# Joining 32-row inverses to 64 rows on TensorE, so that a gated delta rule is solved in two blocks instead of four

## The chip, the cores and the metric

One Trainium2 chip, one program on its eight NeuronCores, with no exchange between them. The time is that of the slowest core, in microseconds (us), the median of several executions.

## The reference

Two layers in sequence, each followed by a layer norm. The second is a local-attention network and isn't touched. The first is a delta rule with a decay, for each batch row, 8 heads and 8 modes per head, with a 64x64 state for each:

```
for t in range(1024):
    S = S * exp(g[t])                        # decay
    dv = (v[t] - k[t] @ S) * beta[t]         # delta: what the state already says of k is taken off
    S = S + outer(k[t], dv)
    y[t] = q[t] @ S
o = sum over modes of mode_w * y;  out = (o * sigmoid(x @ Wg)) @ Wo
```

## The kernel before, in words

Each core takes one batch row; it runs the recurrence over the tokens and keeps 640 of the 1024 positions. Time is cut into chunks of C = 128 tokens. A **round** is one chunk for one group of four heads (the four *lanes* b, 8 modes i each, so 32 systems); there are 2 groups of 8 chunks, 16 rounds. In the first three chunks of a group no output is needed (light rounds 0 to 2 and 8 to 10); the other ten are *full*: they also work out the output from the queries.

In a round the token-by-token recurrence becomes a triangular system (I - A) u = w of 128 rows for every lane and mode. A is a product of keys times decays (`decayed_products` writes it, transposed, to `am`). w is made of the values less what the state gives for the keys: TensorE multiplies keys with the state into PSUM (`with_state`), ScalarE copies that to `w_`, and `less_state` multiplies it in place by a gate and adds the values, on VectorE in full rounds, on GpSimd in light ones.

The system is solved in four blocks of Q = 32 rows. The inverse of each 32-row diagonal block is formed by VectorE, one round ahead: `take_blocks` transposes the diagonal blocks so that each of the 128 partitions holds one 32x32 system; `invert_rows` forms rows 1 to 15 of both 16-row halves at once, by a product and a sum for each row; `finish_inverses` joins the two halves to 32 rows with four products and four sums over partition-wide tensors, and transposes the result to `invt`. The solve then alternates between three engines: `times_inverse(k)` (TensorE, 32 f32 matmuls over a 32x32 tile), `copy_u(k)` (ScalarE, one copy for each lane), `less_earlier(k)` (TensorE, 32 matmuls of the earlier u with `am`), `add_earlier(k)` (VectorE, one addition for each lane), and again.

Every f32 matmul shows as two instructions in the profile, each with a weight load.

The order is written out by hand in one list of periods for each engine. In a period, m is the round that is solved, n the next one (its decays, its A and its inverses are made), n2 the one after (its projections, norms and rotations). Each engine runs its list strictly in order, with semaphore waits. VectorE's list in a period is: `less_state(m)` if full, `decayed_products(n)`, `take_blocks(n)`, the three `add_earlier(m)` with `invert_rows(n)` between them, u times a gate (L1248), rows 13 to 15, in full rounds a sum over modes (L1258), and `finish_inverses(n)`. TensorE's is: state products of m, `log_decays(n)`, `keys_with_keys(n)`, the solve of m (which waits for `invt`), the state's update, the outputs of m, `keys_with_queries(n)` and `turn_keys(n)`. The products of n with keys and queries use two PSUM rooms `pf[0]` and `pf[1]` by turns for the four lanes; `take_room` makes TensorE wait until the room's last reader is done. In full rounds the key-query products are copied by ScalarE (`copy_kq`) and multiplied by the decays on GpSimd (L1130).

## Time and profile before

| | us |
|---|---|
| median of 3 executions | 1940.47 (1936.64 to 1949.56) |
| profiled execution, slowest core, first to last instruction | 1935.8 |
| spans of the eight cores | 1923.3 to 1935.8 |
| mean granted TensorE clock of the cores | 0.754 to 0.760 |
| delta stage in it, round 0's solve to the last output | about 209 to 1628 |
| the six light periods | 246 + 241 |
| the nine full periods, without the last | 486 + 390 |

Each timed number is an execution as a whole; the profiled one gives its span on the slowest core, 4.7 us under the median of the executions. A granted clock of 1.0 is 2.4 GHz, 0.5 is 1.2 GHz; a value between the two is a stretch with both.

### The profile page before, as it was taken

To read this page: it belongs to the slowest core of one execution; us is meant where nothing else is said; L and a number is where in the kernel's file an instruction comes from. 1 tells how busy PE (TensorE), PEld (TensorE's weight loads), DVE (VectorE), ACT (ScalarE), POOL (GpSimd) and SP (SyncE) were. 2 spreads that over 40 slices of the span, in tenths; PEclk is the share of its full clock that TensorE was granted. 3 is DMA by queue.
4 is the path that set the end of the run, shared out by engine and by line. 5 is a ranking of instruction groups with operands and counts; after the bars stand their busy time and mean duration, and the time that the engine had idled before them with its cause. 6 is when DMAs were issued, how large, how long until landed. Compare 5 with 4: busy or idle time off the path is not lost. (4 is left out here: it accounts for less than half of the span.)

```text
span 1935.8 us, 33747 instructions; the slowest of 8 cores (1923.3 to 1935.8 us)
## 1 busy us (share of the span) xinstructions
PE 1580.1 (82%) x13962; PEld 1398.0 (72%) x13962; DVE 1389.9 (72%) x1568; ACT 693.1 (36%) x1429; POOL 994.8 (51%) x677
## 2 busy tenths in 40 slices
PE   0346689898989898989998998989898987687685
PEld 0224679796979797968888796979797976376474
DVE  7747785969597969695875969796969772554553
ACT  1353142433343333332342434333333222454462
POOL 5316062839384938471553748493938342620521
PEclk9766585867697868675785868786869577898797
DMA  1030000000000000100000000000000002300000
GB/s 33 19 104 5 1 4 1 4 3 3 1 7 2 7 15 7 63 10 1 7 4 1 4 3 3 2 7 2 7 2 5 2 4 69 94 1 1 0 1 8
DMA packets 19161, 24.98 MB, mean 13 GB/s; under 512 B 4528, under 2 KB 15322, under 8 KB 18498
## 3 DMA queue, kind: packets, MB, share of 16 engines
q1 hardware_dynamic: 18146, 22.49, 3.7%
q8 instruction: 113, 1.85, 0.4%
q10 hardware_dynamic: 864, 0.33, 0.1%
q14 instruction: 38, 0.31, 0.1%
HBM read 15.67 MB, written 7.14 MB: 12 GB/s over the span
## 5 line engine op out<-in xcount | busy, mean ns | idle before, releaser
L827 PE MATMUL ps_main<-delta_w,delta_invt 32*32 32x64 f32 x4096 | 368.6, 271 | 10.7 <-DVE delta_w L563 9.2
L994 ACT ACTIVATE delta_u<-ps_main 32x512 f32<-32x512 f32 x256 | 150.7, 589 | 627.7 <-PE ps_main L827 627.7
L827 PEld LDWEIGHTS ps_main<-delta_w,delta_invt 32*32 32x32 f32 x4096 | 354.5, 154 | 19.7 <-issue 18.9
L1218 DVE TENSOR_TENSOR delta_w<-delta_w,ps_main 32x512 f32<-32x512 f32 x192 | 129.8, 686 | 277.8 <-PE ps_main L810 277.0
L810 PE MATMUL ps_main<-delta_u,delta_am 32*32 32x64 f32 (+2 forms) x3072 | 316.3, 299 | 0.0
L810 PEld LDWEIGHTS ps_main<-delta_u,delta_am 32*32 32x32 f32 (+2 forms) x3072 | 306.1, 165 | 13.3 <-issue 13.1
L1073 POOL TENSOR_TENSOR delta_rotated<-delta_xqk,cs 128x1024 f32<-128x1024 f32 x104 | 286.4, 2754 | 16.7 <-ACT delta_xqk L950 11.3
L1062 POOL TENSOR_SCALAR delta_rn<-delta_ss 128x2 f32<-128x2 f32 (+1 forms) x64 | 22.1, 345 | 463.7 <-ACT delta_sq L926 460.8
L770 PE MATMUL ps_front<-delta_kr 64*128 64x128 f32 x1024 | 104.4, 372 | 120.8 <-DVE delta_am L1152 115.7
L1130 POOL TENSOR_TENSOR delta_qm<-delta_qm,delta_decay 128x1024 f32<-128x1024 f32 x40 | 147.2, 3709 | 82.9 <-ACT delta_qm L967 82.8
L770 PEld LDWEIGHTS ps_front<-delta_kr 64*128 64x128 f32 x1024 | 94.0, 274 | 126.8 <-DVE delta_am L1152 121.6
L1171 DVE TENSOR_TENSOR delta_terms<-delta_blk,delta_inv 128x2 f32<-128x2 f32 (+14 forms) x240 | 137.5, 573 | 7.7
L1162 DVE STREAM_TRANSPOSE delta_blk<-delta_am 32x1024 f32<-32x1024 f32 x64 | 124.0, 1937 | 2.0
L1076 POOL TENSOR_TENSOR delta_kr<-delta_rotated 128x512 f32<-128x512 f32 x64 | 122.4, 1913 | 5.0
L1152 DVE SCALAR_TENSOR_TENSOR delta_am<-ps_front,delta_decay 128x1024 f32<-128x1024 f32 x64 | 77.0, 1222 | 41.6 <-PE ps_front L770 41.1
L561 DVE TENSOR_TENSOR delta_w<-delta_w,delta_gates 128x512 f32<-128x512 f32 x40 | 98.5, 2462 | 0.0
L1189 DVE TENSOR_TENSOR delta_qs<-delta_inv,delta_blk 128x2048 f32<-128x2048 f32 x16 | 90.1, 5630 | 0.0
L961 ACT ACTIVATE delta_decay<-ps_front 128x1024 f32<-128x1024 f32 x64 | 65.4, 1029 | 53.7 <-PE ps_front L759 53.6
L1175 DVE TENSOR_REDUCE delta_inv<-delta_terms 128x2 f32<-128x2 f32 (+14 forms) x240 | 78.2, 326 | 8.2
L902 PE MATMUL ps_main<-delta_w,delta_qm 128*128 128x128 f32 x640 | 80.1, 279 | 0.0
L1125 POOL TENSOR_TENSOR delta_w<-delta_u,modew 128x512 f32<-128x512 f32 x40 | 47.1, 1206 | 60.4 <-ACT delta_u L994 60.4
L902 PEld LDWEIGHTS ps_main<-delta_w,delta_qm 128*128 128x128 f32 x640 | 75.9, 195 | 1.1
(287 smaller groups left out, 3026.9 us busy)
## 6 DMA issues: line engine op xcount, KB each, us to landing
scratch_cs_s<-setup_turns SPq DMA_DIRECT2D x1, 2048.0 KB, 12.3
cs<-scratch_cs_s SPq DMA_DIRECT2D x1, 2048.0 KB, 7.8
kept_wqkv<-in_wqkv SPq DMA_DIRECT2D x2, 768.0 KB
wh<-in_Wh SPq DMA_DIRECT2D x2, 640.0 KB, 8.3
scratch_rows_s<-setup_rows SPq DMA_DIRECT2D x2, 640.0 KB
delta_rows<-scratch_rows_s SPq DMA_DIRECT2D x16, 80.0 KB
scratch_o_s<-delta_inter SPq DMA_DIRECT2D x10, 128.0 KB, 1.7
scratch_gate_s<-setup_gate SPq DMA_DIRECT2D x2, 512.0 KB, 4.4
```

The source lines that it names most:

```text
L561: ops.tensor_tensor(w_[b][:], w_[b][:], over(gate[:, b, 0:M], DV), ALU.mult).then_inc(q["ks_scaled"], 1)
L770: mm = nc.tensor.matmul(pfm[b][:, place(i), :], keys[own, i // 2, :], right[own, i // 2, :], start=True, stop=True)
L810: mm = nc.tensor.matmul(pmv[b][rows_k, i, :], am[m.r % 2][b][0:k * Q, place(i), rows_k], u_[b][0:k * Q, i, :], start=True, stop=True)
L827: mm = nc.tensor.matmul(pmv[b][rows_k, i, :], invt[rows_k, :, b * M + place(i)], w_[b][rows_k, i, :], start=True, stop=True)
L902: nc.tensor.matmul(pm[b][:, 0:2 * DV], qm[b][:, place(i), :], twice(w_[b][:, i, :]), start=(i == 0), stop=False)
L994: nc.scalar.activation(u_[b][rows_k], pmv[b][rows_k], ACT.Copy).then_inc(u_copied[k], 1)
L1073: nc.gpsimd.tensor_tensor(rotated[:], x, cs[:, :, b], ALU.mult).then_inc(q["rot_product"], 1)
L1076: nc.gpsimd.tensor_tensor(dst, rotated[:, 0], rotated[:, 1], ALU.add).then_inc(done, 1)
L1130: nc.gpsimd.tensor_tensor(qm[b][:], qm[b][:], decay[b][:], ALU.mult).then_inc(q["qm_ready"], 1)
L1162: nc.vector.transpose(blk[rows_k].rearrange("p t s -> p (t s)"), am4[n.r % 2][rows_k, :, :, rows_k].rearrange("p b m t -> p t (b m)"))\
L1171: nc.vector.tensor_tensor(prod, blk_diag[:, :, i, 0:i].unsqueeze(2).broadcast_to([P, 2, i, i]), inv_diag[:, :, 0:i, 0:i].rearrange("p g j ...
L1218: nc.vector.tensor_tensor(w_[b][rows_k], w_[b][rows_k], pmv[b][rows_k], ALU.add).then_inc(r_ready[k - 1], 1)
```

## The change

`finish_inverses` and `invert_rows` keep the inverse transposed in its lane, so that their products read it in order; a small copy of one 16x16 block (`t22`) is new. A second transpose writes the inverse in its other orientation over `blk` (`invn`).

At the start of the solve of m, `blocks_across` multiplies the off-diagonal 32x32 block of each 64-row block with the inverse above it (64 matmuls of 32x32 with 32 columns, which go by turns to two separate tiles of the array and two PSUM banks), ScalarE copies the result (`copy_across`), `join_blocks` multiplies by the inverse below (64 more), and `copy_joined` writes the result into `am`, where `place_inverses` has put the 32-row inverses. All of this stands ahead of `keys_with_keys(n)` on TensorE, and takes PSUM room 1. The solve then has two steps of R = 64 rows, with 64x64 tiles.

`less_state` multiplies by the gate in place in PSUM, always on VectorE, and adds the values on the way to `w_`; the ScalarE copy is gone. The queries' products are multiplied by the decays by VectorE from PSUM (`decayed_queries`), at the end of its list; `copy_kq` and the GpSimd product are gone, and a room is given back when `qm_ready` rises.

```diff
@@ -552,15 +554,14 @@
-def less_state(nc, eng, q, m, w_, v_, gate):
-    ops = nc.vector if m.full else nc.gpsimd
-    eng.wait_ge(q["v_copied"], nth(m.r, L - 1))
+def less_state(nc, dve, q, m, w_, pmv, v_, gate):
+    dve.wait_ge(q["v_copied"], nth(m.r, L - 1))
...
-        eng.wait_ge(q["ks_copied"], nth(m.k, b))
-        ops.tensor_tensor(w_[b][:], w_[b][:], over(gate[:, b, 0:M], DV), ALU.mult).then_inc(q["ks_scaled"], 1)
-        eng.wait_ge(q["ks_scaled"], nth(m.k, b))
-        ops.tensor_tensor(w_[b][:], w_[b][:], times(v_[m.r % 2][:, b, :], M), ALU.add).then_inc(q["w_ready"], 1)
+        dve.wait_ge(q["ks_ps"], nth(m.k, b))
+        nc.vector.tensor_tensor(pmv[b], pmv[b], over(gate[:, b, 0:M], DV), ALU.mult).then_inc(q["ks_scaled"], 1)
+        dve.wait_ge(q["ks_scaled"], nth(m.k, b))
+        nc.vector.tensor_tensor(w_[b][:], pmv[b], times(v_[m.r % 2][:, b, :], M), ALU.add).then_inc(q["w_ready"], 1)
@@ -612,6 +613,8 @@
...
+        invn = blk_room[:, 0:Q * Q].rearrange("p (s u) -> p s u", u=L * M)
+        across = terms[:].rearrange("p (u s) -> p u s", s=Q)
@@ -801,18 +804,45 @@
...
+            def blocks_across(m):
+                pe.wait_ge(q["invt_ready"], m.r + 1)
+                take_room(1, q["across_copied"], 2 * (m.r + 1))
+                for half in range(2):
+                    for j in range(L * M // 2):
+                        for pair in range(2):
+                            up, low = slice(2 * pair * Q, (2 * pair + 1) * Q), slice((2 * pair + 1) * Q, (2 * pair + 2) * Q)
+                            u = (pair + half) % 2 * (L * M // 2) + j
+                            mm = nc.tensor.matmul(pf[1][low, u * Q:(u + 1) * Q], am4[m.r % 2][up, u // M, u % M, low],
+                                                  invn[up, :, u], start=True, stop=True)
+                mm.then_inc(q["across_ps"], 1)
+            def join_blocks(m):
+                take_room(1, q["joined_copied"], 2 * (m.r + 1))
+                for half in range(2):
+                    for j in range(L * M // 2):
+                        for pair in range(2):
+                            up, low = slice(2 * pair * Q, (2 * pair + 1) * Q), slice((2 * pair + 1) * Q, (2 * pair + 2) * Q)
+                            u = (pair + half) % 2 * (L * M // 2) + j
+                            mm = nc.tensor.matmul(pf[1][up, u * Q:(u + 1) * Q], across[low, u, :], invt[low, :, u],
+                                                  start=True, stop=True)
+                mm.then_inc(q["joined_ps"], 1)
...
-                rows_k = slice(k * Q, (k + 1) * Q)
+                rows_k = slice(k * R, (k + 1) * R)
...
-                        mm = nc.tensor.matmul(pmv[b][rows_k, i, :], am[m.r % 2][b][0:k * Q, place(i), rows_k],
-                                              u_[b][0:k * Q, i, :], start=True, stop=True)
+                        mm = nc.tensor.matmul(pmv[b][rows_k, i, :], am[m.r % 2][b][0:k * R, place(i), rows_k],
+                                              u_[b][0:k * R, i, :], start=True, stop=True)
...
-                rows_k = slice(k * Q, (k + 1) * Q)
+                rows_k = slice(k * R, (k + 1) * R)
+                if k == 0:
+                    wait_apart(pe, q["joined_copied"], 2 * (m.r + 1), apart)
@@ -824,7 +854,7 @@
...
-                        mm = nc.tensor.matmul(pmv[b][rows_k, i, :], invt[rows_k, :, b * M + place(i)],
+                        mm = nc.tensor.matmul(pmv[b][rows_k, i, :], am[m.r % 2][b][rows_k, place(i), rows_k],
@@ -849,35 +879,29 @@
...
-                        pe.wait_ge(q["ks_copied"], nth(m.k, b))
+                        pe.wait_ge(q["w_ready"], nth(m.r, b))
...
+                blocks_across(m)
...
-                    log_decays(n)
+                    log_decays(n, (0,))
+                join_blocks(m)
...
+                    log_decays(n, (1, 2, 3))
...
-                pe.wait_ge(q["invt_ready"], m.r + 1)
...
+                if n2:
+                    project(n2, (0, 1))
...
-                    project(n2, (0, 1))
-                less_earlier(m, 2)
-                times_inverse(m, 2)
-                less_earlier(m, 3)
-                if n2:
...
-                times_inverse(m, 3)
-                if n2:
...
-                        pe.wait_ge(u_copied[NQ - 1], nth(m.r, b))
+                        pe.wait_ge(u_copied[NR - 1], nth(m.r, b))
@@ -987,21 +1005,38 @@
...
+            def place_inverses(m):
+                act.wait_ge(q["invt_ready"], m.r + 1)
+                for k in range(NQ):
+                    own = slice(k * Q, (k + 1) * Q)
+                    nc.scalar.activation(am4[m.r % 2][own, :, :, own].rearrange("p b m t -> p (b m) t"),
+                                         invt[own].rearrange("p t u -> p u t"), ACT.Copy)
+            def copy_across(m):
+                act.wait_ge(q["across_ps"], m.r + 1)
+                for pair in range(2):
+                    low = slice((2 * pair + 1) * Q, (2 * pair + 2) * Q)
+                    nc.scalar.activation(across[low].rearrange("p u s -> p (u s)"), pf[1][low],
+                                         ACT.Copy).then_inc(q["across_copied"], 1)
+            def copy_joined(m):
+                act.wait_ge(q["joined_ps"], m.r + 1)
+                for pair in range(2):
+                    up, low = slice(2 * pair * Q, (2 * pair + 1) * Q), slice((2 * pair + 1) * Q, (2 * pair + 2) * Q)
+                    nc.scalar.activation(am4[m.r % 2][up, :, :, low].rearrange("p b m t -> p (b m) t"),
+                                         pf[1][up].rearrange("p (u t) -> p u t", t=Q),
+                                         ACT.Copy).then_inc(q["joined_copied"], 1)
...
-                rows_k = slice(k * Q, (k + 1) * Q)
+                rows_k = slice(k * R, (k + 1) * R)
...
-                if n and not m.meets:
-                    decays(n)
...
-                    if m.meets:
-                        act.wait_ge(q["ks_ps"], nth(m.k, b))
-                        nc.scalar.activation(w_[b][:].rearrange("p m v -> p (m v)"), pm[b][:], ACT.Copy)\
-                          .then_inc(q["ks_copied"], 1)
-                    else:
+                    if not m.meets:
@@ -1015,18 +1050,20 @@
...
-                if n and m.meets:
-                    decays(n)
+                place_inverses(m)
+                copy_across(m)
+                if n:
+                    decays(n, (0,))
+                copy_joined(m)
+                if n:
+                    decays(n, (1, 2, 3))
...
+                if n2:
+                    squares_and_values(n2, (0, 1))
+                    normalise(n2, (0, 1))
...
-                    squares_and_values(n2, (0, 1))
-                copy_u(m, 2)
-                if n2:
-                    normalise(n2, (0, 1))
...
-                copy_u(m, 3)
-                if n2:
@@ -1095,11 +1130,9 @@
...
-                if m.meets and not m.full:
-                    less_state(nc, pool, q, m, w_, v_, gate)
...
-                    pool.wait_ge(q["ks_copied"], nth(m.k, b))
+                    pool.wait_ge(q["ks_ps"], nth(m.k, b))
@@ -1168,51 +1197,60 @@
...
-                    nc.vector.tensor_tensor(prod, blk_diag[:, :, i, 0:i].unsqueeze(2).broadcast_to([P, 2, i, i]),
-                                            inv_diag[:, :, 0:i, 0:i].rearrange("p g j c -> p g c j"),
-                                            ALU.mult).then_inc(q["inv_step"], 1)
-                    dve.wait_ge(q["inv_step"], n.r * steps + (2 * i - 1))
-                    nc.vector.tensor_reduce(inv_diag[:, :, i, 0:i], prod, AXX, ALU.add).then_inc(q["inv_step"], 1)
-                    dve.wait_ge(q["inv_step"], n.r * steps + 2 * i)
+                    inv_steps.then(nc.vector.tensor_tensor(
+                        prod, blk_diag[:, :, i, 0:i].unsqueeze(2).broadcast_to([P, 2, i, i]), inv_diag[:, :, 0:i, 0:i],
+                        ALU.mult))
+                    inv_steps.then(nc.vector.tensor_reduce(inv_diag[:, :, 0:i, i], prod, AXX, ALU.add))
...
-                mid = blk[:, 0:HQ, HQ:Q]
...
-                def sums(parts, step):
+                def sums(parts):
...
-                        n_t, n_j, n_c = left.shape[1], left.shape[2], right.shape[2]
+                        n_t, n_j, n_c = left.shape[1], left.shape[2], right.shape[1]
...
-                            right.rearrange("p j c -> p c j").unsqueeze(1).broadcast_to([P, n_t, n_c, n_j]), ALU.mult)
+                            right.unsqueeze(1).broadcast_to([P, n_t, n_c, n_j]), ALU.mult)
...
-                    mul.then_inc(q["inv_step"], 1)
-                    dve.wait_ge(q["inv_step"], n.r * steps + (step + 1))
+                    inv_steps.then(mul)
...
-                    red.then_inc(q["inv_step"], 1)
-                    dve.wait_ge(q["inv_step"], n.r * steps + (step + 2))
+                    inv_steps.then(red)
...
-                a21, t11, t22 = blk[:, HQ:Q, 0:HQ], inv[:, 0:HQ, 0:HQ], inv[:, HQ:Q, HQ:Q]
-                sums(((mid[:, :, E:HQ], a21[:, :, E:HQ], t11[:, E:HQ, E:HQ]),
-                      (mid[:, :, 0:E], a21, t11[:, :, 0:E])), steps - 4)
-                sums(((inv[:, HQ:HQ + E, 0:HQ], t22[:, 0:E, 0:E], mid[:, 0:E, :]),
-                      (inv[:, HQ + E:Q, 0:HQ], t22[:, E:HQ, :], mid)), steps - 2)
+                a21, u11 = blk[:, HQ:Q, 0:HQ], inv[:, 0:HQ, 0:HQ]
+                mid, u21 = blk[:, 0:HQ, HQ:Q], inv[:, 0:HQ, HQ:Q]
+                t22 = blk[:, HQ:Q, HQ:Q]
+                nc.vector.tensor_copy(t22, inv[:, HQ:Q, HQ:Q].rearrange("p j t -> p t j"))
+                mid_by_t, u21_by_t = mid.rearrange("p c t -> p t c"), u21.rearrange("p c t -> p t c")
+                sums(((mid_by_t[:, :, E:HQ], a21[:, :, E:HQ], u11[:, E:HQ, E:HQ]),
+                      (mid_by_t[:, :, 0:E], a21, u11[:, 0:E, :])))
+                sums(((u21_by_t[:, 0:E, :], t22[:, 0:E, 0:E], mid[:, :, 0:E]),
+                      (u21_by_t[:, E:HQ, :], t22[:, E:HQ, :], mid)))
...
-                    dve.wait_ge(u_copied[NQ - 1], nth(n.r - 1, L - 1))
+                    dve.wait_ge(q["joined_copied"], 2 * n.r)
+                by_lane = inv_room[:, 0:Q * Q]
+                nc.vector.transpose(blk_room[:, 0:Q * Q], by_lane)
...
-                                    inv_room[:, 0:Q * Q]).then_inc(q["invt_ready"], 1)
+                                    by_lane.rearrange("p (s t) -> p t s", s=Q)).then_inc(q["invt_ready"], 1)
+            def decayed_queries(n, lanes):
+                for b in lanes:
+                    dve.wait_ge(q["kq_ps"], nth(n.f, b))
+                    if n.f > 0:
+                        dve.wait_ge(q["o_ps"], nth(n.f - 1, b))
+                    nc.vector.tensor_tensor(qm[b][:], pfm[b], decay[b][:], ALU.mult).then_inc(q["qm_ready"], 1)
...
-                rows_k = slice(k * Q, (k + 1) * Q)
+                rows_k = slice(k * R, (k + 1) * R)
@@ -1226,8 +1264,8 @@
...
-                if m.full:
-                    less_state(nc, dve, q, m, w_, v_, gate)
+                if m.meets:
+                    less_state(nc, dve, q, m, w_, pmv, v_, gate)
@@ -1235,16 +1273,10 @@
...
-                    invert_rows(n, range(1, 8))
-                add_earlier(m, 2)
-                if n:
-                    invert_rows(n, range(8, 10))
-                add_earlier(m, 3)
-                if n:
-                    invert_rows(n, range(10, 13))
+                    invert_rows(n, range(1, 13))
...
-                        dve.wait_ge(u_copied[NQ - 1], nth(m.r, b))
+                        dve.wait_ge(u_copied[NR - 1], nth(m.r, b))
@@ -1259,6 +1291,8 @@
...
+                if n and n.full:
+                    decayed_queries(n, range(L))
```

## Rows read from the trace of the kernel before

**Rows 1.** The page: its span, and busy us by engine (share of the span) xinstructions:

```profile
span 1935.8 us, 33747 instructions; the slowest of 8 cores (1923.3 to 1935.8 us)
...
PE 1580.1 (82%) x13962; PEld 1398.0 (72%) x13962; DVE 1389.9 (72%) x1568; ACT 693.1 (36%) x1429; POOL 994.8 (51%) x677
```

**Rows 2.** Waits, first row: who waited for whom, us in total, times, longest:

```profile
ACT delta_u L994 <- PE ps_main L827: 627.7, 256, 31.8
```

**Rows 3.** Timeline, VectorE: start us, us, the transpose that ends each round's inverse:

```profile
207.63 1.25 DVE L1211 STREAM_TRANSPOSE delta_invt<-delta_inv 128x1024 f32<-128x1024 f32 x1
...
453.50 1.25 DVE L1211 STREAM_TRANSPOSE delta_invt<-delta_inv 128x1024 f32<-128x1024 f32 x1
...
939.97 1.25 DVE L1211 STREAM_TRANSPOSE delta_invt<-delta_inv 128x1024 f32<-128x1024 f32 x1
...
1180.85 1.25 DVE L1211 STREAM_TRANSPOSE delta_invt<-delta_inv 128x1024 f32<-128x1024 f32 x1
...
1571.24 1.25 DVE L1211 STREAM_TRANSPOSE delta_invt<-delta_inv 128x1024 f32<-128x1024 f32 x1
```

**Rows 4.** Windows: us; busy by engine (instructions); PEclk (granted clock); DMA share; GB/s:

```profile
300.00:342.00 42.00, 42.00 (x403) 39.92 (x402) 19.58 (x39) 11.20 (x28) 4.19 (x7) 0.55 0.01 1
```

**Rows 5.** Timeline, VectorE, the light period that solves round 1:

```profile
288.67 1.25 DVE L1211 STREAM_TRANSPOSE delta_invt<-delta_inv 128x1024 f32<-128x1024 f32 x1
...
295.06 1.22 DVE L1152 SCALAR_TENSOR_TENSOR delta_am<-ps_front,delta_decay 128x1024 f32<-128x1024 f32 x1 [0.48 <-PE ps_front L770]
...
342.06 2.50 DVE L1248 TENSOR_TENSOR delta_am<-delta_u,delta_gates 128x512 f32<-128x512 f32 x4
...
348.94 3.40 DVE L1189 TENSOR_TENSOR delta_terms<-delta_blk,delta_inv 128x1024 f32<-128x1024 f32 x1
...
371.98 1.25 DVE L1211 STREAM_TRANSPOSE delta_invt<-delta_inv 128x1024 f32<-128x1024 f32 x1
```

**Rows 6.** Groups by form: busy us, mean ns of one; idle before, releaser:

```profile
L1152 DVE SCALAR_TENSOR_TENSOR delta_am<-ps_front,delta_decay 128x1024 f32<-128x1024 f32 x64 | 77.0, 1222 | 41.6 <-PE ps_front L770 41.1
...
L1218 DVE TENSOR_TENSOR delta_w<-delta_w,ps_main 32x512 f32<-32x512 f32 x192 | 129.8, 686 | 277.8 <-PE ps_main L810 277.0
...
L961 ACT ACTIVATE delta_decay<-ps_front 128x1024 f32<-128x1024 f32 x64 | 65.4, 1029 | 53.7 <-PE ps_front L759 53.6
...
L1196 DVE TENSOR_REDUCE delta_inv<-delta_qs 128x128 f32<-128x2048 f32 x16 | 36.4, 2275 | 0.0
...
L1162 DVE STREAM_TRANSPOSE delta_blk<-delta_am 32x1024 f32<-32x1024 f32 x64 | 124.0, 1937 | 2.0
...
L1175 DVE TENSOR_REDUCE delta_inv<-delta_terms 128x30 f32<-128x450 f32 x16 | 10.0, 622 | 0.6
```

**Rows 7.** Timeline, VectorE: single operations, with GpSimd idle or busy beside them:

```profile
347.29 0.96 DVE L1171 TENSOR_TENSOR delta_terms<-delta_blk,delta_inv 128x450 f32<-128x450 f32 x1
...
648.77 0.65 DVE L561 TENSOR_TENSOR delta_w<-delta_w,delta_gates 128x512 f32<-128x512 f32 x1
...
659.97 2.83 DVE L561 TENSOR_TENSOR delta_w<-delta_w,delta_gates 128x512 f32<-128x512 f32 x1
...
662.83 1.63 DVE L563 TENSOR_TENSOR delta_w<-delta_w,delta_v 128x512 f32<-128x512 f32 x1
...
719.14 3.93 DVE L1258 TENSOR_REDUCE delta_inter<-delta_qs 128x64 f32<-128x512 f32 x4
...
724.99 3.82 DVE L1189 TENSOR_TENSOR delta_qs<-delta_blk,delta_inv 128x2048 f32<-128x2048 f32 x1
```

**Rows 8.** Timeline, TensorE: whole runs of one kind of matmul (xinstructions):

```profile
324.12 7.04 PE L827 MATMUL ps_main<-delta_w,delta_invt 32*32 32x64 f32 x64
...
339.05 3.84 PE L827 MATMUL ps_main<-delta_w,delta_invt 32*32 32x64 f32 x64
...
641.52 3.74 PE L800 MATMUL ps_main<-delta_state,delta_kr 128*128 128x128 f32 x32
...
728.01 2.06 PE L770 MATMUL ps_front<-delta_qr,delta_kr 64*128 64x128 f32 x32
```

31 lines of the change are left out of this document (11 added, 20 removed).

## Prediction

> **What bounds the kernel now.** First the page: its span and the busy time of the engines. The span is 1935.8 us, and TensorE is busy for 1580.1 of it, 82% [rows 1]. That makes it look like the bound, but a share doesn't say what the end waits for. So next the transposes that end each round's inverse on VectorE, the one event that every period has once [rows 3]: light periods take (453.50 - 207.63 + 1180.85 - 939.97) / 6 = 81.1 us, full ones (939.97 - 453.50 + 1571.24 - 1180.85) / 9 = 97.4 us. The sum is 1364 us, seven tenths of the span: the change is worth what it does to these two numbers.
>
> Then the waits: ScalarE's copies of u wait 627.7 us for `times_inverse` [rows 2], and the window of one solve shows TensorE busy without a gap at a granted clock of 0.55, with VectorE busy for under half of the time [rows 4]. So during the solve TensorE is what comes last: steps of 64 small matmul instructions at 7.04 us each at the lower clock, 3.84 us at the upper [rows 8]. Before and after the solve it is VectorE. In the light period that begins at 289.9 (288.67 + 1.25) the decayed products end at 296.3, u is there at 342.06, the join begins at 348.94 and ends at 373.2 [rows 5]: some 46 us with transposes and solve, then 31 us of VectorE alone. In full periods VectorE has 15.7 us more at the start: `less_state` is four pairs of a product and an addition with two SBUF inputs, and the product takes 0.65 us with GpSimd at rest and 2.83 us beside it, the addition 1.63 there (0.65 + 1.63 + 3 x 4.46) [rows 7].
>
> The path is thus a ring, VectorE (inverse of n) to TensorE (solve of m) to VectorE. What shortens the solve counts, as long as nothing is put on the ring in its place; and the change does put two steps there.
>
> **The change, part by part, for a light period**, from the end of the inverse (0) to the end of the next.
>
> *Across and join, new.* 64 matmuls each, so 128 instructions of 32x32 with 32 columns. No row has this form. The nearest is the 32x32 tile with 64 columns, 7.04 us / 64 = 0.110 us at the lower clock and 3.84 / 64 = 0.060 at the upper [rows 8]. Half the columns at the lower clock give 0.055. That is what I take, with no gain counted from the two tiles. The lower bound is that two tiles overlap in full, as the 64x128 pairs do (2.06 us / 32 = 0.064 us for 128 columns, when the 128x128 form takes 3.74 / 32 = 0.117 [rows 8]): 0.0275. The upper bound is that 32 columns cost as much as 64, and that nothing overlaps: 0.110. So 7.0 us each, between 3.5 and 14.1. The lower clock is taken because the solve's 32-row matmuls were at it with TensorE busy all the time [rows 4].
>
> The Trainium skill (TensorE: Matmul & The Clock Gate, "Part 1: The HAM clock gate") has it that activity releases the throttle; by that rule alone the gapless windows here should be at the upper level, and they are not [rows 4]. Were it so after the change, the adds below would wait only for the transposes, and the sum would be some 10 us lower.
>
> *The copies.* Two of 32x1024 from PSUM after each; the nearest is ScalarE's exponential over 1024 columns, 1.03 us [rows 6]: 2.2 us. `place_inverses`, four copies of 1024, takes 4.1 us beside the 7.0 of across, so nothing; should its strided reading double it, 8.2 us stick out by 1.4. Across, copy, join and copy end at 18.7.
>
> *Decays and keys.* Before, `log_decays` and the first two lanes of `keys_with_keys` were done while VectorE finished the inverse. Now they are queued behind the join: room 1 is free at 18.7. One lane of log decays 0.9, three exponentials at 1.03, then four lanes of key products by turns with the four decayed products on VectorE (1.22 each [rows 6]), which share the two rooms: 10.4 us to the end of the last decayed product, at 29.1. Before, that point was at 6.4 (296.3 - 289.9).
>
> `less_state` now lies beside this: 2 x 0.69 us a lane, priced by the addition that also has one PSUM and one SBUF input (0.686 [rows 6]), 6 us, covered by the 18.7. If across and join cost far less, this cover still holds down to 6.
>
> *Transposes* 4 x 1.94 [rows 6]: 36.9. TensorE meanwhile does `times_inverse(0)`, a projection and `less_earlier(1)`: 64 instructions each of 64 columns, which cost 3.8 or 7.0 us by the clock; with 5.4, about midway, the last addition ends at 40.3. `times_inverse(1)` ends at about 45.
>
> *Rows 1 to 12* of the inverse: 24 instructions. The product of row 15 took 0.96 us [rows 7], when the sum that reads the same 450 elements in order took 0.62 [rows 6]; I price all products like their sums. That makes 7.5 us, to 47.8. u is ready 2 us before, so VectorE is last, no longer TensorE. Then u times gate 2.5 [rows 5], 50.3, and rows 13 to 15 3.5, 53.8.
>
> *The join to 32 rows.* The large product took 3.82 us with GpSimd idle [rows 7] against 2.28 for a sum of as many elements in order [rows 6]. With two products and two sums of 2048 (4 x 2.28), as many of 1024 (4 x 1.22 by halves and a fixed part), the small copy 0.4, and transposes of 1.25 [rows 3] and 1.94 (strided, as [rows 6]), it is 17.6 us. The products keep two SBUF inputs, and GpSimd's rotations still run beside them: 2.4 us for this, so 20 us against the 24.3 of before (373.2 - 348.94 [rows 5]). The end is at 73.8, against 81.1: 7.3 us less, six times: 44 us.
>
> **Full periods** add three things. First, the queries: `decayed_queries` is queued behind the whole join on VectorE, and holds both PSUM rooms. TensorE must give lanes 2 and 3 of the key-query products, `turn_keys(n)` and the next period's state products behind it. From the end of the inverse: 4 products at 1.22 us, 4.9; the last rooms come free at 3.7 and 4.9, and `turn_keys`, 0.93 us a lane (3.74 / 4 [rows 8]) with a 0.6 copy between uses of a room, ends at 7.7. Before, all this lay beside the join. Second, state products and `less_state`: the first lane 0.9, then 1.5 a lane on VectorE, the last lane's query product behind it: 8.0 until across can start, against 15.7 before, when log decays and keys ran beside it. Third, the sum over modes, 3.9 [rows 7], as before. 73.8 + 7.7 + 8.0 + 4.0 = 93.5 against 97.4: 3.9 less, nine times, 35 us, and 4 more where `turn_keys` is missing (round 7).
>
> GpSimd loses the queries' products and the light rounds' `less_state`; it isn't on the ring, and what this gives is only less contention. Round 0's inverse, with no solve beside it, gains some 4 us. The last period loses its gap and its waits but has two solve steps for four: 1 us less.
>
> **The sum** is 44 + 35 + 4 + 4 + 1 = 88 us less than the profiled execution, 1935.8 to 1848 on its span; with the 4.7 us by which the median of the executions lies above that span, **1852 us**.
>
> **Rivals.**
>
> 1. *The tiles overlap* (0.0275 us an instruction). For it: the 64x128 pairs do so, and the order by turns and the two banks leave it free. Against: each instruction also has its weight load, and no row is below 0.060. 3.5 us less, twice, in 16 rounds: 112 less, 1740 us.
>
> 2. *Small matmuls cost a fixed amount, slower than before.* Its place is across and join, with nothing beside them on the ring; at 0.110 us they add 7.0 us twice in 16 rounds, 225 us: 2077 us. The break-even is at 0.055 + 88 / 4096 = 0.076 us an instruction (4096 = 256 x 16). For it: no row shows that 32 columns are cheaper than 64. Against: the 64- and 128-column rows scale with the columns. The Trainium skill (TensorEngine Tiling (Array Packing), "Instruction Overhead") says that a matmul of one column takes as long as one of 60, and that no tiling factor should be taken from a dimension that is already small; by that rule this rival comes true, unless the two tiles overlap.
>
> 3. *The clock and the strided copies.* The two solve steps stay at the lower clock, 7.0 us each: `less_earlier` ends at 42.8 and the additions 3.4 us later, 15 times, 51 us; `place_inverses` at double cost sticks out by 1.4 us (light) or 2.1 (full), 27 us. 1852 + 78 = 1930 us.
>
> 4. *The order of reading isn't what made the products slow*, but their two inputs. Then they keep their prices: 2 x 1.54 + 2 x 0.76 in the join and 1.9 in the rows, 6.5 us in 16 rounds, 104 us: 1956 us. Against it: a product with two SBUF inputs and 512 elements took 0.65 us [rows 7], in step with its size.
>
> **Chances.** Forecast 0.48, with its own range 1800 to 1900; rivals 0.18, 0.15, 0.12 and 0.07 in this order. The range of 8 in 10 takes in rival 1, 3 and 4 and leaves out most of 2: 1740 to 1985. A measurement of this kernel tells 1% (19 us) from no change. Faster by more: the forecast, rival 1 and a third of rival 3, 0.70; within 1%: the rest of 3 and most of 4, 0.15; slower 0.15.
>
> **What the profile will show.** Right: 128 instructions of across in 6 to 8 us; the waits of u for `times_inverse` down to a third; `less_state` 0.7 us an operation whatever GpSimd does; the 2048-element product at 2.3 us; in full periods a gap on VectorE of 4 us after the queries' products, and in all a longer one ahead of the decayed products, which is where the solve's gain goes. Periods of 74 and 93 us. Wrong: across at under 4 or over 10 us, or periods that differ between light and full by something other than 20 us.

## The result and the profile after

The changed kernel takes **2025.6 us** (median, 2024.7 to 2026.2); the kernel before, run on the same chip, 1939.4. The ratio is 1.0425, with an interval of 1.0373 to 1.0477: 4% slower, where 1852 us had been forecast, in a range of 1740 to 1985. Size and sign were both wrong. A few executions of any of these kernels ran a per cent or two longer, with a lower granted clock on one die, and every time in this document is the median of the others (the expectations below put kernel 11 at 1719 us, with one of them counted; it is 1715.8).

First the page of the changed kernel:

```profile
span 2024.4 us, 33328 instructions; the slowest of 8 cores (2011.5 to 2024.4 us)
...
PE 1377.8 (68%) x13962; PEld 1148.1 (57%) x13962; DVE 1283.0 (63%) x1544; ACT 741.5 (37%) x1333; POOL 782.3 (39%) x605
```

Against [rows 1] TensorE has 202 us less work and GpSimd 213 us less (994.8 to 782.3), and the kernel is longer: the engines do less and wait more. For what, the waits say (us in total, times, longest):

```profile
DVE delta_am L1181 <- PE ps_front L773: 428.1, 41, 28.8
...
ACT delta_u L1035 <- PE ps_main L857: 208.0, 128, 7.7
...
PE ps_front L773 <- DVE delta_qm L1250: 154.7, 10, 19.6
```

The wait that the change aims at fell from 627.7 us [rows 2] to 208.0. VectorE's wait in front of the decayed products (L1181), for the products of keys with keys, was 41.1 us [rows 6] and is 428.1, its largest. The periods, from one inverse to the next as in [rows 3], went from 81.1 to 83.4 us (light) and from 97.4 to 105.6 us (full): 6 x 2.2 + 9 x 8.2 = 87 us, nearly all of the 88.6 between the two profiled executions.

The light period that solves round 1 answers to [rows 5]. The timeline (start us, us, engine, line, operation, x instructions, idle before):

```profile
288.33 1.86 DVE L1241 STREAM_TRANSPOSE delta_invt<-delta_inv 128x1024 f32<-128x1024 f32 x1
...
290.23 7.78 ACT L1013 ACTIVATE delta_am<-delta_invt 32x1024 f32<-32x1024 f32 x4 [21.55 <-DVE delta_invt L1241]
...
290.25 3.82 PE L816 MATMUL ps_front<-delta_blk,delta_am 32*32 32x32 f32 x128 [18.63 <-DVE delta_invt L1241]
...
298.02 2.06 ACT L1020 ACTIVATE delta_terms<-ps_front 32x1024 f32<-32x1024 f32 x2
...
300.13 3.83 PE L828 MATMUL ps_front<-delta_invt,delta_terms 32*32 32x32 f32 x128 [3.05 <-ACT delta_terms L1020]
...
304.00 2.05 ACT L1027 ACTIVATE delta_am<-ps_front 32x1024 f32<-32x1024 f32 x2 [2.88 <-PE ps_front L828]
...
306.20 0.58 PE L756 MATMUL ps_front<-delta_laterb,delta_identb 128*128 128x512 bf16 x1 [2.24 <-ACT delta_am L1027]
...
315.38 1.02 ACT L985 ACTIVATE delta_decay<-ps_front 128x1024 f32<-128x1024 f32 x1 [1.99 <-PE ps_front L762]
...
317.15 1.22 DVE L1181 SCALAR_TENSOR_TENSOR delta_am<-ps_front,delta_decay 128x1024 f32<-128x1024 f32 x1 [21.50 <-PE ps_front L773]
...
320.37 2.35 DVE L1181 SCALAR_TENSOR_TENSOR delta_am<-ps_front,delta_decay 128x1024 f32<-128x1024 f32 x2 [0.29 <-PE ps_front L773]
...
322.76 7.79 DVE L1191 STREAM_TRANSPOSE delta_blk<-delta_am 32x1024 f32<-32x1024 f32 x4
...
330.58 2.51 DVE L1256 TENSOR_TENSOR delta_w<-delta_w,ps_main 64x512 f32<-64x512 f32 x4
...
340.42 2.50 DVE L1280 TENSOR_TENSOR delta_am<-delta_u,delta_gates 128x512 f32<-128x512 f32 x4
...
343.91 2.79 DVE L1200 TENSOR_TENSOR delta_terms<-delta_blk,delta_inv 128x392 f32<-128x392 f32 x1
...
352.96 4.49 DVE L1215 TENSOR_TENSOR delta_qs<-delta_blk,delta_inv 128x2048 f32<-128x2048 f32 x1
...
362.08 3.35 DVE L1215 TENSOR_TENSOR delta_qs<-delta_blk 128x2048 f32<-128x2048 f32 x1
...
370.08 1.90 DVE L1241 STREAM_TRANSPOSE delta_invt<-delta_inv 128x1024 f32<-128x1024 f32 x1
```

The inverse is ready at 290.2; call this 0. Across takes 3.8 us, but the copy of its result starts only at 298.0, because ScalarE is placing the 32-row inverses (L1013) with 1.95 us a copy. The join's result is in SBUF at 306.1 (+15.9). Only then do the last three lanes of log decays start on TensorE, 3.0 us apart, and the decayed products end at 322.7 (+32.5; it was +6.4 before). Near the bottom are products of 392 elements at 2.79 us and of 2048 at up to 4.49 us; GpSimd rotates keys beside both:

```profile
343.88 2.40 POOL L1108 TENSOR_TENSOR delta_rotated<-delta_xqk,cs 128x1024 f32<-128x1024 f32 x1
...
352.04 3.27 POOL L1108 TENSOR_TENSOR delta_rotated<-delta_xqk,cs 128x1024 f32<-128x1024 f32 x1
```

GpSimd's instruction begins first both times, at 343.88 and 352.04, and VectorE's ends 0.42 us and 2.14 us after it. Alone they would take about 0.6 and 2.3 us: in these rows VectorE's product looks as if it waited for GpSimd's instruction to end.

Windows of the same kernel (from:to, us, busy by engine, granted clock, DMA share, GB/s), three of the light period and one of a full period's across:

```profile
290.25:294.07 3.82, 3.82 (x129) 3.75 (x129) 3.72 (x6) 3.81 (x2) 0.00 (x0) 0.50 0.02 4
...
306.20:317.15 10.95, 10.95 (x56) 5.67 (x58) 0.00 (x1) 3.07 (x3) 0.00 (x0) 0.50 0.03 7
...
321.23:325.17 3.94, 3.94 (x67) 3.87 (x65) 3.87 (x4) 1.77 (x3) 0.00 (x0) 1.00 0.00 0
...
801.40:805.20 3.80, 3.80 (x130) 3.73 (x129) 0.00 (x0) 3.67 (x3) 3.73 (x4) 0.93 0.02 4
```

Across runs at a granted clock of 0.50 in the light period and of 0.93 in the full one, in 3.82 and 3.80 us. The log decays run at 0.50, behind stretches in which TensorE waited; the first step of the solve runs at 1.00 and takes 3.94 us.

A full period has this stretch ahead of across:

```profile
783.95 2.36 DVE L1250 TENSOR_TENSOR delta_qm<-ps_front,delta_decay 128x1024 f32<-128x1024 f32 x2
...
788.94 4.88 PE L797 MATMUL ps_front<-turn,delta_kr 128*128 128x128 f32 x32
...
789.06 1.22 DVE L1250 TENSOR_TENSOR delta_qm<-ps_front,delta_decay 128x1024 f32<-128x1024 f32 x1 [0.48 <-PE ps_front L773]
...
794.85 0.70 DVE L562 TENSOR_TENSOR ps_main<-ps_main,delta_gates 128x512 f32<-128x512 f32 x1 [4.56 <-PE ps_main L803]
...
799.58 0.69 DVE L564 TENSOR_TENSOR delta_w<-ps_main,delta_v 128x512 f32<-128x512 f32 x1
...
801.52 0.60 ACT L1051 ACTIVATE delta_qs<-ps_main 128x512 f32<-128x512 f32 x1 [0.74 <-PE ps_main L803]
...
801.41 3.80 PE L816 MATMUL ps_front<-delta_blk,delta_am 32*32 32x32 f32 x128
...
829.01 1.22 DVE L1181 SCALAR_TENSOR_TENSOR delta_am<-ps_front,delta_decay 128x1024 f32<-128x1024 f32 x1 [28.75 <-PE ps_front L773]
```

The queries' products (L1250) hold both PSUM rooms until 790.3, `turn_keys` (L797) ends at 793.8, `less_state` lasts from 794.85 to 800.3, and across starts 17.5 us after the inverse. VectorE then stands for 28.75 us.

Each step of the sum, measured from the end of the last inverse (means over the six light periods and the eight full ones that still carry a state), beside the forecast:

| step ends, us | light, forecast | light | full, forecast | full |
|---|---|---|---|---|
| last copy of the join | 18.7 | 15.9 | 34.4 | 33.8 |
| decayed products | 29.1 | 32.4 | 44.8 | 50.4 |
| transposes | 36.9 | 40.2 | 52.6 | 58.3 |
| additions | 40.3 | 42.8 | 56.0 | 60.8 |
| rows 1 to 12 | 47.8 | 51.1 | 63.5 | 71.1 |
| u times gate | 50.3 | 56.1 | 66.0 | 76.3 |
| rows 13 to 15 | 53.8 | 61.2 | 69.5 | 82.9 |
| sum over modes | | | 73.5 | 86.8 |
| join to 32 rows | 73.8 | 83.4 | 93.5 | 107.2 |

(The ninth full period, round 7, takes 93.2 us; with it the mean is the 105.6 above.)

### The profile page after: what moved, and what is told of

The parts are those of the page before. It is cut to its first block and busy times, and to the rows that moved or that the text cites. A ratio compares the mean times of both kernels' runs of the same rounds, so it can differ in the third digit from the quotient of the medians.

```text
span 2024.4 us, 33328 instructions; the slowest of 8 cores (2011.5 to 2024.4 us)
## 1 busy us (share of the span) xinstructions
PE 1377.8 (68%) x13962; PEld 1148.1 (57%) x13962; DVE 1283.0 (63%) x1544; ACT 741.5 (37%) x1333; POOL 782.3 (39%) x605
## 5 line engine op out<-in xcount | busy, mean ns | idle before, releaser
L1181 DVE SCALAR_TENSOR_TENSOR delta_am<-ps_front,delta_decay 128x1024 f32<-128x1024 f32 x64 | 77.1, 1222 | 429.0 <-PE ps_front L773 428.1
L857 PE MATMUL ps_main<-delta_w,delta_am 64*64 64x64 f32 x2048 | 158.3, 249 | 21.7 <-DVE delta_w L1256 19.2
L857 PEld LDWEIGHTS ps_main<-delta_w,delta_am 64*64 64x64 f32 x2048 | 153.5, 163 | 25.2 <-issue 23.4
L1013 ACT ACTIVATE delta_am<-delta_invt 32x1024 f32<-32x1024 f32 x64 | 124.7, 1948 | 114.6 <-DVE delta_invt L1241 114.0
L773 PE MATMUL ps_front<-delta_qr,delta_kr 64*128 64x128 f32 x640 | 58.3, 353 | 155.9 <-DVE delta_qm L1250 154.7
L1035 ACT ACTIVATE delta_u<-ps_main 64x512 f32<-64x512 f32 x128 | 75.8, 592 | 208.0 <-PE ps_main L857 208.0
L816 PE MATMUL ps_front<-delta_blk,delta_am 32*32 32x32 f32 x2048 | 60.9, 228 | 107.6 <-DVE delta_invt L1241 107.6
L816 PEld LDWEIGHTS ps_front<-delta_blk,delta_am 32*32 32x32 f32 x2048 | 58.6, 130 | 110.0 <-DVE delta_invt L1241 108.8
L991 ACT ACTIVATE delta_kt<-ps_front 128x512 f32<-128x512 f32 x56 | 33.5, 598 | 195.1 <-PE ps_front L797 195.1
L828 PE MATMUL ps_front<-delta_invt,delta_terms 32*32 32x32 f32 x2048 | 61.3, 229 | 62.9 <-ACT delta_terms L1020 62.9
L756 PE MATMUL ps_front<-delta_laterb,delta_identb 128*128 128x512 bf16 x128 | 76.3, 596 | 35.4 <-ACT delta_am L1027 33.6
L828 PEld LDWEIGHTS ps_front<-delta_invt,delta_terms 32*32 32x32 f32 x2048 | 59.1, 143 | 66.8 <-ACT delta_terms L1020 66.8
```

The lines of the kernel that those rows point to most:

```text
L756: nc.tensor.matmul(o, identb[:], times(laterb[:], 4), start=True, stop=False, skip_group_check=True)
L773: mm = nc.tensor.matmul(pfm[b][:, place(i), :], keys[own, i // 2, :], right[own, i // 2, :], start=True, stop=True)
L816: mm = nc.tensor.matmul(pf[1][low, u * Q:(u + 1) * Q], am4[m.r % 2][up, u // M, u % M, low], invn[up, :, u], start=True, stop=True)
L828: mm = nc.tensor.matmul(pf[1][up, u * Q:(u + 1) * Q], across[low, u, :], invt[low, :, u], start=True, stop=True)
L857: mm = nc.tensor.matmul(pmv[b][rows_k, i, :], am[m.r % 2][b][rows_k, place(i), rows_k], w_[b][rows_k, i, :], start=True, stop=True)
L1013: nc.scalar.activation(am4[m.r % 2][own, :, :, own].rearrange("p b m t -> p (b m) t"), invt[own].rearrange("p t u -> p u t"), ACT.Copy)
```

## The experiments

My theory after this reading: the join and the solve in two blocks are a gain, and the loss comes from what the change queues behind it: log decays behind the join, copies behind the placing, queries behind the inverse, and GpSimd's work beside VectorE where VectorE is last. The rival for all of them: the ring is bound by something else, and each of these is covered. Times are medians; ratios are to the kernel before, run beside them, and "less" or "more" is against the changed kernel unless another is named. "Light" and "full" are the mean periods of the profiled execution.

| kernel | us | ratio (interval) | light | full |
|---|---|---|---|---|
| before | 1938 to 1942 | 1 | 81.1 | 97.4 |
| changed | 2025.6 | 1.0425 (1.0373 to 1.0477) | 83.4 | 105.6 |
| 1 log decays ahead | 1965.2 | 1.013 (1.0096 to 1.0163) | 77.8 | 102.4 |
| 2 placing split | 1981.2 | 1.0208 (1.0169 to 1.0247) | 80.7 | 102.6 |
| 3 queries as before | 1901.3 | 0.9797 (0.9757 to 0.9837) | 80.6 | 93.5 |
| 4 all three | 1758.0 | 0.9064 (0.9034 to 0.9093) | 71.9 | 84.4 |
| 5 state's part as before | 2010.9 | 1.039 (1.0318 to 1.0461) | 83.5 | 104.5 |
| 6 no join | 1870.6 | 0.9646 (0.9612 to 0.9679) | 73.2 | 95.6 |
| 7 small rotations | 1926.2 | 0.992 (0.9899 to 0.9941) | 75.6 | 99.5 |
| 8 same tile in a row | 2065.7 | 1.064 (1.0617 to 1.0662) | 86.3 | 107.6 |
| 9 everything ahead | 1733.3 | 0.8944 (0.8929 to 0.8959) | 71.3 | 82.6 |
| 10 join only | 1835.4 | 0.9468 (0.9454 to 0.9483) | 80.9 | 87.6 |
| 11 everything ahead, state as before | **1715.8** | **0.8862** (0.8842 to 0.8882) | 70.2 | 82.3 |
| 12 transposed inverse only | 1890.4 | 0.9751 (0.9731 to 0.977) | 76.7 | 96.6 |
| 13 additions late | 1757.8 | 0.9052 (0.9039 to 0.9066) | 67.9 | 87.3 |
| 14 state's part only | 1927.2 | 0.9923 (0.9908 to 0.9937) | 84.1 | 94.2 |
| 15 queries only | 2007.5 | 1.0337 (1.0312 to 1.0361) | 82.2 | 103.7 |
| 16 additions late in light rounds | 1729.8 | 0.8894 (0.8831 to 0.8956) | 67.9 | 84.6 |

**1. Log decays ahead.**

```diff
+                if n:
+                    log_decays(n, (0, 1))
...
                 blocks_across(m)
                 if n:
-                    log_decays(n, (0,))
+                    log_decays(n, (2,))
                 join_blocks(m)
                 if n:
-                    log_decays(n, (1, 2, 3))
+                    log_decays(n, (3,))
```

with ScalarE's exponentials in the same order.

> The changed kernel with the log decays of lanes 0 and 1 (TensorE and their exponentials on ScalarE) moved ahead of blocks_across, so that they run while VectorE still finishes the inverse or less_state; lanes 2 and 3 go where lanes 0 and 1 to 3 were. Theory: three lanes of log decays, each two halves of 1.5 us at the lower clock, stand on the ring after the join; two of them leave it, some 6 us in 15 periods, 85 us less than the changed kernel (2025 to about 1940). Rival: the key products of n wait for the exponentials and rooms in any order, and the gain is under 30 us.

60 us less: 5.6 us a light period, for which two lanes at 3.0 us stand. The theory held, at seven tenths of its size; a full period gives 3.3 us, because there the two lanes now stand ahead of across, which starts 3.2 us later.

**2. Placing split.**

```diff
-                place_inverses(m)
+                place_inverses(m, (0, 1))
                 copy_across(m)
+                place_inverses(m, (2, 3))
```

> The changed kernel with two of the four copies of place_inverses ahead of copy_across and two behind it. Theory: place_inverses at 1.95 us a copy holds copy_across back by 3.9 us in every round, and half of it fits beside the join: 3.9 us less in 16 rounds, 60 us less (2025 to about 1965). Rival: what comes last there is TensorE's across, which ended long before, or the copies only move the wait to copy_joined: under 15 us.

44 us less, 2.7 us a light period, where the join's last copy ends at 12.9 for 15.9: the placing had held the join back. The theory had 3.9 us in each round.

**3. Queries as before**: `copy_kq` on ScalarE and the product on GpSimd again, in place of `decayed_queries`.

> The changed kernel with the queries as before: ScalarE copies the key-query products out of PSUM and GpSimd multiplies them by the decays. Theory: decayed_queries holds the rooms, turn_keys and the state products behind the inverse, and adds 4.9 us of VectorE; without it less_state starts at the end of the inverse and across some 8 us after, not 17.5: 8 to 10 us less in nine full periods, 70 to 90 us less, minus up to 30 for contention with GpSimd's four products of 3.7 us, so 1950 to 1985. Rival: the products on GpSimd slow VectorE's join and rotations by what is gained, and the time stays within 20 us.

124 us less, more than expected. In a full period, 12 us shorter, the decayed products begin 9.8 us sooner (35.1 for 44.9), and u times gate with rows 13 to 15 takes 2.9 us less. Light periods, in which the edit changes nothing, lose 2.8 us, 2.5 of them there too: u times gate, 5.0 us in the mean before, takes 2.5, and the keys' rotation hardly overlaps it. What moved the two apart was not tested.

**4. All three.**

> All three edits of this call at once. Theory: they stand at different places of the ring and add up: 85 + 60 + 60 us, 2025 to about 1820, faster than the kernel before. Rival: they hide each other, since the gain of one is waiting for the same key products: no more than the largest alone plus 30 us, 1910 or more.

267 us less, where the three alone add to 229. Most of the rest is what the first edit cost in full periods: with the queries' products gone it puts across off by 0.2 us (7.7 for 7.5), not by 3.2.

**5. The state's part as before.** ScalarE's copy and the old `less_state`.

> The changed kernel with the state's part of w taken as in the kernel before: ScalarE copies it out of PSUM, GpSimd (light rounds) or VectorE (full rounds) scales it and adds the values. If only the ring of waits counts, a light round does not move, because this work lies far ahead of its reader; in a full round the queries' products with the state no longer wait for VectorE's eight products, so that the join starts some 1.8 us sooner: 9 times 1.8 = 16 us, 2010 us. The rival: products in SBUF meet GpSimd's rotations, and ScalarE's four more copies hold the placing of the inverses back: 3 us or more in each of 9 full rounds, 2050 us or above.

15 us less, as the theory had it; experiment 10 tells why so little.

**6. No join**: `blocks_across`, `join_blocks` and their copies left out, so that the solve lacks the off-diagonal 32-row blocks of the inverses.

> The changed kernel without the join: both sets of 128 small matmuls and the four copies between and behind them are left out (the off-diagonal 32x32 blocks of the 64-row inverses are not formed, so the solve uses other numbers); the placing of the 32-row inverses stays. It prices the join where it stands. My theory: besides its own chain, the join holds the log decays of the lanes behind it, so that the decayed products would start about 14 us sooner in each of the 15 rounds: -210 us, 1815 us. The rival: its own chain alone, 15.9 us less the 7.8 us of placing that stays, 8.1 us a round: -122 us, 1905 us.

155 us less, 10 us a period, between the two: its own chain is 8.1, and two more must lie in what waits behind it; which work that is was not told apart.

**7. Small rotations.**

```diff
+                w = slice(0, C if n.r < 2 or j == 0 else 16)
```

on the product and the sum of `rotate`: from the third round on 112 of 128 columns of the keys stay unrotated. The queries' rotation (j = 0) stays whole.

> The changed kernel with the rotation of the keys on GpSimd cut to 16 of 128 columns from the third round on (the other columns of the rotated keys are left as they were), so that GpSimd hardly works beside the last rows and the finish of the inverses. If the contention of GpSimd and VectorE has only moved there, rows 13 to 15 fall from 6.1 to about 3.5 us and the finish from 23 to about 20 us: 5 us in each of 15 rounds, -75 us, 1950 us. The rival: VectorE's longer products there are of its own making, or something else is late instead: within 15 us of the changed kernel, 2010 us or above.

99 us less, the theory's side and more than its size. Light periods lose 7.8 us, all behind the additions: u times gate 5.0 to 2.8, rows 13 to 15 5.1 to 3.5, the finish (the join to 32 rows) 22.2 to 18.1. The same product in the changed kernel and in this one, grouped by form:

```profile
L1215 DVE TENSOR_TENSOR delta_qs<-delta_blk,delta_inv 128x2048 f32<-128x2048 f32 x16 | 57.2, 3578 | 0.0
```

```profile
L1218 DVE TENSOR_TENSOR delta_qs<-delta_blk,delta_inv 128x2048 f32<-128x2048 f32 x16 | 37.1, 2322 | 0.0
```

3.58 us against 2.32. GpSimd is not on the ring, and its rotation of keys yet lengthens a light period by 9% and a full one by 6%. The Trainium skill (VectorE: DVE Perf Modes, "Two Vector instructions with no wait between them") describes the second of two SBUF inputs as read through an interface shared with GpSimd; these rows agree, and so does `less_state`, with one of its inputs in PSUM: 0.69 to 0.70 us beside GpSimd or not.

**8. Same tile in a row.**

```diff
-                    for j in range(L * M // 2):
-                        for pair in range(2):
+                    for pair in range(2):
+                        for j in range(L * M // 2):
```

> The changed kernel with the 128 small matmuls of each half of the join ordered so that 16 in a row go to the same pair of blocks, in place of alternating between the two pairs; the same instructions otherwise. If the two pairs' matmuls overlap now, which is why one takes 0.030 us and not 0.055, each set grows from 3.8 us to about 7 us: 6.4 us a round and 96 us in all, 2120 us. The rival: one instruction takes 0.030 us whatever its neighbour is, and the order is worth nothing: 2025 us.

40 us more. Across in the changed kernel:

```profile
L816 PE MATMUL ps_front<-delta_blk,delta_am 32*32 32x32 f32 x2048 | 60.9, 228 | 107.6 <-DVE delta_invt L1241 107.6
```

and with the same tile in a row:

```profile
L816 PE MATMUL ps_front<-delta_blk,delta_am 32*32 32x32 f32 x2048 | 108.6, 229 | 106.3 <-DVE delta_invt L1241 106.3
```

128 instructions take 6.8 us (108.6 / 16) in place of 3.8, so the tiles overlap. Of 2 x 3 us only the join's come through (its last copy ends at 18.9 for 15.9), 15 times 3 = 45 us, since across lies beside the placing. The expectation had counted both.

**9. Everything ahead.** On the fourth: all four lanes of log decays and lane 0's products of keys ahead of across, lanes in the order 0, 2, 1, 3.

> The kernel with all three edits (log decays and placing moved, queries as before), carried further: the log decays and exponentials of all four lanes stand ahead of the inverse, the products of keys with keys go in the order of lanes 0, 2, 1, 3, lane 0's ahead of the join and only those of lanes 1 and 3, which share their PSUM room with the join, behind it. By my theory the ring is then placing of two 3.9, copy 2.1, join 3.8, copy 2.1 and two lanes of keys and decayed products 5.4 us: the decayed products end 17.5 us after the inverse in a light round, where they end at 23.0 with three edits: 15 times 5.5 = 82 us off 1758, 1675 us. The rival: this work is late by its own engines (TensorE's and ScalarE's work now stands beside the finish of the inverses, and the solve starts where it did), and less than half comes: 1720 us or above.

25 us less than the fourth: the rival's side. The decayed products of a light period do end at 18.8 (23.2 in the fourth), but the additions still end at 33.9 (33.6 in the fourth); experiment 13 shows what holds them.

**10. Join only**: 3 and 5 together.

> The changed kernel with both side edits undone: queries' products and the state's part of w as in the kernel before; the join, the two-block solve and the transposed inverse stay. If the parts add up (-124 for the queries, -15 for the state), 1886 us: the join with the solve in two blocks is by itself about 50 us faster than the kernel before. The rival: the two together bring GpSimd and VectorE into each other's way and the sum isn't reached: 1920 us or above.

190 us less, 51 more than the sum of 3 and 5. The full periods tell why. With the state's part on VectorE (kernel 3), the end of an inverse and the start of across:

```profile
824.95 1.89 DVE L1253 STREAM_TRANSPOSE delta_invt<-delta_inv 128x1024 f32<-128x1024 f32 x1
...
828.36 6.47 PE L803 MATMUL ps_main<-delta_state,delta_qr 128*128 128x128 f32 x32 [10.12 <-DVE delta_w L564]
...
834.75 3.80 PE L816 MATMUL ps_front<-delta_blk,delta_am 32*32 32x32 f32 x128
```

and with it undone (kernel 10):

```profile
796.92 1.89 DVE L1260 STREAM_TRANSPOSE delta_invt<-delta_inv 128x1024 f32<-128x1024 f32 x1
...
798.86 3.83 PE L817 MATMUL ps_front<-delta_blk,delta_am 32*32 32x32 f32 x128 [5.07 <-DVE delta_invt L1260]
```

There the queries' products with the state wait for `less_state`, which VectorE's list holds behind the inverse, and across is queued behind them: 7.9 us. Here across starts at once. In the changed kernel the same wait lay behind that of the queries' products, and undoing it alone gave little. The periods bear it out: full ones of 93.5 against 87.6 us, and light ones that hardly differ (80.6, 80.9).

**11. Everything ahead, state's part as before.**

> The previous best arrangement (everything ahead of the join that can be) with the state's part of w as in the kernel before. In the changed kernel this was worth 1.7 us in each full round. If it is the same here, 15 us less than with the state's part formed from PSUM: 1660 us where that gives 1675. The rival: ScalarE now has four exponentials and four copies ahead of the placing, which lie on the ring: 15 us more or above, 1690 us.

17 us less than kernel 9, near the theory's 15 (its 1660 rested on a kernel 9 of 1675 us): the best kernel, 11% faster than before.

**12. Transposed inverse only**, in the kernel before.

> The kernel before with one part of the change alone: the inverse is kept transposed, so that the products over it read contiguous rows; four blocks, the order of the engines and everything else as before. My theory: VectorE's product of 2048 elements takes the same 2.28 us either way, and the part is worth nothing or some 20 us at most by the finish of the inverses (23.5 us before, 22.2 us in the changed kernel, in 15 rounds): 1920 to 1940 us. The rival: reading with a stride costs VectorE in each of the 15 rows as well, and the part is worth 3 us a round or more: 1895 us or below.

48 us less than the kernel before: the rival. The product of 2048, grouped by form, in the kernel before:

```profile
L1189 DVE TENSOR_TENSOR delta_qs<-delta_blk,delta_inv 128x2048 f32<-128x2048 f32 x16 | 70.7, 4417 | 0.0
```

and in this one:

```profile
L1188 DVE TENSOR_TENSOR delta_qs<-delta_blk,delta_inv 128x2048 f32<-128x2048 f32 x16 | 45.2, 2827 | 0.0
```

2.83 us for 4.42; the finish of a light period takes 20.3 us for 23.5. My expectation sized this by the finish of two kernels with different contention.

**13. Additions late.** On kernel 11: `invert_rows` 1 to 11, then `add_earlier`, then 12 to 15 and u times gate.

> The arrangement with everything ahead of the join and the state's part as before, and now VectorE's rows 1 to 11 of the next inverse stand ahead of the additions of the solve and rows 12 to 15 between them and ue. By my theory the gain of going ahead was lost because VectorE stands 6.4 us in each round waiting for the solve's products, with its rows behind that wait in program order: 15 times some 5 us, 1640 us. The rival: the solve on TensorE is by now itself what ends last (its two blocks at the lower clock take 7 us each), so that ue waits instead: within 25 us of the arrangement it starts from (1719), 1695 us or above.

42 us more than kernel 11: the theory fell. Kernel 11 first, the solve's first step and the first addition of a light period in the timeline:

```profile
289.50 7.08 PE L861 MATMUL ps_main<-delta_w,delta_am 64*64 64x64 f32 x64
...
301.01 0.69 DVE L1277 TENSOR_TENSOR delta_w<-delta_w,ps_main 64x512 f32<-64x512 f32 x1 [2.37 <-PE ps_main L842]
```

and the window of that first step:

```profile
289.50:296.58 7.08, 7.08 (x67) 6.96 (x65) 6.87 (x4) 1.77 (x3) 0.00 (x0) 0.50 0.00 0
```

The first step takes 7.08 us, at a granted clock of 0.50; in the changed kernel it took 3.94 at 1.00. Of the 13.7 us by which the decayed products end sooner (18.7 for 32.4), the additions keep only 9.3 (33.5 for 42.8), and VectorE waits. Now kernel 13:

```profile
290.47 3.94 PE L861 MATMUL ps_main<-delta_w,delta_am 64*64 64x64 f32 x64
...
306.00 2.52 DVE L1277 TENSOR_TENSOR delta_w<-delta_w,ps_main 64x512 f32<-64x512 f32 x4
...
306.83 7.05 PE L861 MATMUL ps_main<-delta_w,delta_am 64*64 64x64 f32 x64 [7.27 <-DVE delta_w L1277]
```

and the windows of its two `times_inverse`:

```profile
290.47:294.41 3.94, 3.94 (x67) 3.87 (x65) 3.75 (x3) 1.77 (x3) 0.00 (x0) 1.00 0.00 0
306.83:313.88 7.05, 7.05 (x65) 6.93 (x66) 6.74 (x13) 1.78 (x3) 0.00 (x0) 0.50 0.00 1
```

VectorE doesn't wait any more, but TensorE waits 7.27 us for the additions, and its second `times_inverse` runs at 0.50, after 1.00 in the first. Light periods gain 2.3 us, full ones lose 5.0.

**16. Late in light rounds alone.**

> The arrangement with everything ahead of the join and the state's part as before (1719 us), with VectorE's rows 1 to 9 ahead of the additions of the solve in light rounds alone; full rounds keep the additions first. If light and full rounds are independent, the 6 light rounds give 2.3 us each and the 9 full ones nothing: 1705 us. The rival: the shorter light rounds only let the next round wait longer for the state or for GpSimd's keys: within 5 us of 1719 or above it.

14 us more than kernel 11 by the times, though the intervals of the two ratios overlap. Clearer are the periods: light ones gain 2.3 us again, and full ones, whose order is that of kernel 11, come to 84.6 for 82.3 us. They aren't independent; by what link was not tested.

**14. State's part only**, in the kernel before.

> The kernel before with one part alone: VectorE forms the state's part of w from PSUM, in light rounds too, and the queries' products with the state wait for it. By my theory VectorE reaches this only behind the inverse, so the queries' products, ScalarE's copies of them and the exponentials behind those start later by 4 to 6 us in each of 9 full rounds, and nothing happens in light rounds: +36 to +54 us, 1980 us. The rival: it is hidden, as it was within 15 us in the changed kernel: 1955 us or below.

14 us less than the kernel before: the theory fell here. Full periods shrink by 3.3 us: no join is queued behind the queries' products with the state, and `less_state` on VectorE falls from some 15.7 us [rows 7] to 5.5. Light ones grow by 3: there VectorE now has `less_state` ahead of the decayed products, which begin at 3.6 for 0. In a full period the edit costs only where the join waits behind it.

**15. Queries only**, in the kernel before.

> The kernel before with one part alone: VectorE forms the queries' decayed products from PSUM, behind the inverse, in place of ScalarE's copy and GpSimd's product. By my theory the PSUM rooms come free only behind the inverse, and the turned keys, the products with the state and the log decays queue behind them on TensorE: some 10 us in each of 9 full rounds, less what GpSimd's rotations give back: 2010 to 2030 us. The rival: GpSimd's product of 3.7 us a lane, beside the finish of the inverses, cost as much as this: 1960 us or below.

66 us more than the kernel before, just under the theory's range: 6.3 us in each full period.

## Why the prediction was wrong

**The view of what bounds the kernel** was right: a ring, VectorE to TensorE to VectorE, and the whole loss lies in its periods.

**Across and join.** Sized at 7.0 us each by the nearest row, measured 3.8: the low bound, 0.030 us an instruction, by the overlap that rival 1 named. This was 6.4 us a period in the change's favour, and so rival 1's cause came true without its time. Rival 2's direction, slower than before, came with another cause. By the Trainium skill (TensorEngine Tiling (Array Packing), "Instruction Overhead") a matmul of few columns keeps a price that doesn't fall with them. With one tile in a row (kernel 8) 32 columns cost 0.053 us at either clock level, near the 0.060 of 64 columns at the upper one [rows 8], which agrees; at the lower level 64 columns cost 0.110 [rows 8], so there the price did fall with the columns. The exception that the prediction made, overlap, is what happened. Across under 4 us was one of the prediction's own signs of being wrong, and the other came as well: the two kinds of period differ by 22 us, not 20.

**The placing** was priced as covered by across. It takes 7.8 us, near its upper bound of 8.2, and across, its cover, is only 3.8 long: 4.0 us stick out. Join and copies together: 15.9 for 18.7.

**Log decays behind the join: the step that failed first.** The prediction had "One lane of log decays 0.9" us, and the other two lanes covered by three exponentials at 1.03. A lane has two halves, each with six matmuls, and 0.9 is one half: two lanes start 1.7 us apart in the kernel before (360.10 and 361.81, at a granted clock of 1.00), and here, at a granted clock of 0.50, 3.0 us apart. In the light period shown, the three lanes end 9.2 us after the join's last copy (315.28 against 306.05), where the sum had 4.0, and the products behind them take 7.4 us for the 6.4 that are left of its 10.4. In the mean it is 16.5 us from that copy to the last decayed product, not 10.4: 6.1 us in 15 periods, 92 us, more than the forecast gain. Kernel 1 moves two lanes and gets 60 back.

**"It isn't on the ring, and what this gives is only less contention": the step that failed second.** The sum put contention at 2.4 us, in the finish alone. In the kernel before, the keys' rotation lay beside the finish in light periods (347.52 to 373.46, the finish from 348.94) and beside `less_state` in full ones (744.93 to 762.4), and the queries' rotation beside the solve. Now the light one lies beside rows 13 to 15 and the finish (343.88 to 363.28 in the period shown), and in three of the six beside u times gate too, which takes up to 8.8 us for 2.5. In a full period u times gate lies beside GpSimd's product of u with the mode weights and the start of the keys' rotation, rows 13 to 15 beside the rest of it, and the first rows beside the queries' rotation:

```profile
843.92 2.41 POOL L1108 TENSOR_TENSOR delta_rotated<-delta_xqk,cs 128x1024 f32<-128x1024 f32 x1
...
845.10 1.25 DVE L1200 TENSOR_TENSOR delta_terms<-delta_blk,delta_inv 128x2 f32<-128x2 f32 x1
...
853.38 5.15 POOL L1158 TENSOR_TENSOR delta_w<-delta_u,modew 128x512 f32<-128x512 f32 x4
...
855.25 6.63 DVE L1280 TENSOR_TENSOR delta_am<-delta_u,delta_gates 128x512 f32<-128x512 f32 x4
```

The product of two elements takes 1.25 us, for 0.16 in the light period shown, and ends just as GpSimd's does. Over the forecast, rows 1 to 12 take 0.8 us more in light and 2.8 in full periods, u times gate 2.5 and 2.7, rows 13 to 15 1.6 and 3.1, the finish 2.2 and 0.4: 6 x 7.1 + 8 x 9.0 = 115 us (round 7 has no u times gate and comes out even). Kernel 7 gets 99 back by the keys' rotation alone. The queries' rotation and the product with the mode weights it left as they were, so that their share is read from the traces and not shown by a run. A part of the finish is also the small copy, priced at 0.4 us and 1.1 in the mean (0.48 in kernel 7).

**Against these** stand 2.8 us from the join in light periods, 0.6 in full ones, where across starts at 17.3 for 15.7 us, and 0.9 from the additions in all: 6 x 2.8 + 9 x 0.6 + 15 x 0.9 = 36 us. In all 92 + 115 - 36 = 171 us, for 2025.6 - 1852 = 174.

**The queries** were seen as the gap they are: 7.7 us priced, and across 1.6 us later than forecast. The edit costs 124 us in the changed kernel (kernel 3) where the working had 9 x 7.7 = 69. Of the rest some 2 us in each full period is the start of across (9.8 sooner without the edit), and 2.9 in full and 2.5 in light periods lies in u times gate and rows 13 to 15.

**Right**: u's waits at a third; `less_state` at 0.7 us whatever GpSimd does; the 2048-element product at 2.3 us with GpSimd away (2.32 in kernel 7); the transposes, the sum over modes and, without contention, rows 13 to 15 at 3.5. Reading in order is worth 48 us alone (kernel 12), so rival 4 is out as it stands, though the working had put 104 on it. Rival 3's strided placing came; its lower clock in the solve's first steps didn't (3.94 us at 1.00), until the solve was moved ahead (kernel 11). One row was misread: the product of 0.65 us at 648.77 isn't "with GpSimd at rest", for GpSimd's addition (L1076) begins beside it at 648.78. VectorE's began first, and it takes what such a product takes alone (u times gate, four in 2.50 us [rows 5]), so the sum doesn't change.

**The parts**, then: the transposed inverse -48 alone; with the join and two blocks -103 (kernel 10), so that the join and the two blocks bring 55 by subtraction; the queries +66 alone, 124 or more where the join waits for them; the state's part -14 alone, 66 where the join waits for it (3 against 10).

## What to carry to other kernels

When a step is put on a ring, list all that is queued behind it on its engine and price each with its whole count of instructions, at both clock levels that the traces show for it. A step shortened on one engine moves the work of a third one beside another step: look at what its timeline will lie next to. Two side edits can hide each other's wait, so undo them together as well as one by one.

## What the hardware showed beyond this

Matmuls of 32x32 tiles with 32 columns take 3.80 us for 128 at a granted clock of 0.90 to 1.00 and 3.82 at 0.50, by turns on two tiles, and 6.8 us with one tile in a row: at this size the clock level hardly counts, while the solve's steps of 64 rows and 64 columns take 3.94 us at 1.00 and 7.05 at 0.50. VectorE's small copy, with one input in SBUF, takes 0.39 us where it begins ahead of GpSimd's rotation and 1.80 where that is under way. ScalarE's copy of 32x1024 elements takes 1.02 us from PSUM in order and 1.95 us when it reads SBUF with a stride.
